# Attention stacks moved in four stages, by token half and head half, with the first chain's fills and table load placed elsewhere

### What does this kernel compute?

```python
B, L, D, H, W = (4, 512, 128, 16, 128)   # E = D // H = 8
def _L0_attn_ref(x, ...):
    xn = _ln(x, g1, b1)
    # sliding window attention, softmax over at most 128 keys, own block and the one before
    q, k, v = split(xn @ Wqkv_a + bqkv_a)
    scores = einsum('bhnre,bhnse->bhnrs', qb, kc) / sqrt(E)
    scores = where(mask, scores, -1e30)
    attn = softmax(scores)
    attn_out = heads_joined(einsum('bhnrs,bhnse->bhnre', attn, vc)) @ Wp_a + bp_a
    # linear attention on the same xn, chunks of 128
    q, k = elu(q * E ** -0.5) + 1.0001, elu(k) + 1.0001
    ssm_out = linear_attention(q, k, v) @ Wo_s + bo_s
    x1 = x + (attn_out + ssm_out) @ Wo + bo
    return x1 + gelu(_ln(x1, gm, bm) @ W1 + b1m) @ W2 + b2m
...
def _L3_attn_ref(inputs, wq, bq, wk, bk, wv, bv, wo, bo):
    q = _split_heads(inputs @ wq + bq)
    k = _split_heads(inputs @ wk + bk)
    v = _split_heads(inputs @ wv + bv)
    attn = softmax(einsum('bhqd,bhkd->bhqk', q, k) / sqrt(8))
    return joined(einsum('bhqk,bhkd->bhqd', attn, v)) @ wo + bo
...
x = x + _L0_attn_ref(_layernorm(x), ...)   # attention "a" and linear attention "s"
x = x + _L0_ffn_ref(_layernorm(x), ...)
x = x + _L1_attn_ref(_layernorm(x), ...)   # linear attention "l"
x = x + _L1_ffn_ref(_layernorm(x), ...)
x = x + _L2_attn_ref(_layernorm(x), ...)
x = x + _L2_ffn_ref(_layernorm(x), ...)
x = x + _L3_attn_ref(_layernorm(x), ...)   # attention "f"
x = x + _L3_ffn_ref(_layernorm(x), ...)
```

### What does the change do?

The stacks of both attentions go in four stages, each half of the tokens by half of the heads, and the weights' head order (HEAD_ORDER) puts the heads of a half in one block of partitions. SyncE issues four groups of rows of all stages; the other two groups are issued by GpSimd in the first two stages and by ScalarE in the last two. TensorE waits for a stage ahead of the first unit that reads it. The float32 copy of queries and keys on ScalarE is gone, and the rest is taken from PSUM on VectorE. The projections of "a" and "f" come ahead of their values, those of "s" take all tokens at once, and the values are placed in V after the third parts. ScalarE loads the table of the exponential at its start and fills half of QK_A with zeros; VectorE fills V_A; TensorE runs eight fillers on it before the first norm. The zero fill of the maxima's rows for "f" stands after "a" in GpSimd's queue.

```diff
--- before.py
+++ after.py
...
-HEAD_ORDER = np.array([h * E + e for e in range(E) for h in range(H)])
+HEAD_HALVES = 2
+HPH = H // HEAD_HALVES
+HEAD_ORDER = np.array([(HPH * part + h) * E + e for part in range(HEAD_HALVES) for e in range(E) for h in range(HPH)])
...
                 ["x_in", "own_in", "ident_in", "cf_in", "cb_in", "rows_in", "ones_in", "half_ready",
-                 "v_ready", "zero_a", "wall_L0_first", "out_done"]
+                 "v_ready", "va_ready", "zero_a", "m_zero", "wall_L0_first", "out_done"]
                 + ["wall_" + n for n in ("L0", "L1", "L2", "L3")]
...
-        WARM = {"n0m": 11, "n0f": 9, "n1": 13, "n1f": 10, "n2": 5, "n2f": 12, "n3": 12, "n3f": 6, "a.s1": 8, "f.s1": 24,
+        WARM = {"x": 8, "n0m": 11, "n0f": 9, "n1": 13, "n1f": 10, "n2": 5, "n2f": 12, "n3": 12, "n3f": 6, "a.s1": 8, "f.s1": 24,
                 "lead": 1, "s.ot": 4, "l.ot": 4, "f.ot": 2, "l.turn": 16, "g.back": 24, "spk": 2,
...
                 for i in makes(a, hf):
-                    if a == "s":
-                        pe.wait_ge(S("a.p0"), count("a", hf, i))
                     own = a == "f" and i == 0
...
             else:
+                if a == "s":
+                    for i in range(2):
+                        pe.matmul(bank(6 + i), w(lay, a + ("_wq", "_wk")[i]), NTT[:, :], start=True, stop=True
+                                  ).then_inc(S("s.qk"), 1)
+                else:
+                    for hf in range(HALVES):
+                        heads(hf)
                 for hf in range(HALVES):
-                    heads(hf)
                     values_of(hf)
...
-                v.wait_ge(S("v_ready"), 2 if a == "a" else 4)
+                v.wait_ge(S("va_ready" if a == "a" else "v_ready"), 2)
             v.tensor_copy(V[a][:, TPH * hf:TPH * (hf + 1), :, 0:E],
...
             def made(hf):
-                if a == "s":
-                    act.wait_ge(S("a.p2"), both("a", 1))
                 for i in makes(a, hf):
...
                         act.activation(dst, dst, ACT.Relu).then_inc(S("l.relu"), 1)
-                    elif a == "s":
-                        act.wait_ge(S("s.qk"), n)
-                        if i == 0:
-                            act.wait_ge(S("s.bias"), 1)
-                            bias = vec[:, 2:3]
-                        act.activation(e, src, ACT.Exp, bias=bias, scale=SCALE if i == 0 else 1.0
-                                       ).then_inc(S("s.e"), 1)
-                        act.activation(dst, src, ACT.Relu, bias=bias, scale=SCALE if i == 0 else 1.0
-                                       ).then_inc(S("s.relu"), 1)
                     else:
                         act.wait_ge(S(a + ".qk"), n)
-                        act.activation(dst, src, ACT.Identity, bias=bias).then_inc(S(a + ".f"), 1)
                         act.activation(parts_of(a, i, 0)[:, half(hf)], src, ACT.Identity, bias=bias
...
+            def made_s(i):
+                act.wait_ge(S("a.p2"), both("a", 1))
+                act.wait_ge(S("s.qk"), i + 1)
+                if i == 0:
+                    act.wait_ge(S("s.bias"), 1)
+                bias, scale = (vec[:, 2:3], SCALE) if i == 0 else (w(lay, "s_bk"), 1.0)
+                act.activation((T2, T3)[i][:, :], bank(6 + i), ACT.Exp, bias=bias, scale=scale
+                               ).then_inc(S("s.e"), 1)
+                act.activation((T0, T1)[i][:, :], bank(6 + i), ACT.Relu, bias=bias, scale=scale
+                               ).then_inc(S("s.relu"), 1)
...
                                        ).then_inc(S("l.spread_too"), 1)
+            elif a == "s":
+                for i in range(2):
+                    made_s(i)
             else:
...
                     made(hf)
-                    if a != "s":
-                        second_parts(act, a, hf)
+                    second_parts(act, a, hf)
+                stack(act, a, STAGES[a][2:], BY_OTHERS)
...
             for i in makes(a, hf):
-                src, left = ((T0, T2), (T1, T3))[i]
                 eng.wait_ge(S(a + ".p0"), count(a, hf, i))
-                eng.tensor_tensor(left[:, half(hf)], src[:, half(hf)], parts_of(a, i, 0)[:, half(hf)], ALU.subtract
-                                  ).then_inc(S(a + ".r"), 1)
+                eng.scalar_tensor_tensor(out=(T2, T3)[i][:, half(hf)], in0=hbank(2 * i + hf),
+                                         scalar=w(LAYER[a], a + ("_bq", "_bk")[i]),
+                                         in1=parts_of(a, i, 0)[:, half(hf)], op0=ALU.add, op1=ALU.subtract
+                                         ).then_inc(S(a + ".r"), 1)
...
                 dst, e = (T0, T1)[i][:, half(hf)], (T2, T3)[i][:, half(hf)]
-                g.wait_ge(S("s.e"), count("s", hf, i))
+                g.wait_ge(S("s.e"), i + 1)
                 chain(g.tensor_scalar(e, e, 1.0, LINEAR["s"][0], ALU.min, ALU.add))
-                g.wait_ge(S("s.relu"), count("s", hf, i))
+                g.wait_ge(S("s.relu"), i + 1)
                 g.tensor_tensor(dst, e, dst, ALU.add).then_inc(S("s.f"), 1)
...
                     rest(v, a, hf)
+                    third_parts(v, a, hf)
+                for hf in range(HALVES):
                     vector_v(v, a, hf)
-                    third_parts(v, a, hf)
-        BY_SYNC, BY_GPSIMD = (0, 1, 4, 5), (2, 3)
-        def stack(eng, a, hf, groups):
-            c = half(hf)
-            if a == "a" and hf == 0:
-                eng.wait_ge(S("zero_a"), 2)
-            for g in groups:
-                q, k = Q_PARTS[g], K_PARTS[g]
-                for part in sorted({q, k} if a != "f" or hf else {k}):
-                    eng.wait_ge(S(a + f".p{part}"), both(a, hf))
-                to = QK[a][stacked_rows(g), :, :, c]
-                parts = all_parts(a)[:, q:3 + k + 1:3 + k - q, c]
-                if a == "f" and hf == 0:
-                    to, parts = KS[a][stacked_rows(g), :, c], parts_of(a, 1, k)[:, c]
-                eng.dma_start(to, parts).then_inc(S(a + f".stacked{hf}" + ("" if groups is BY_SYNC else "_too")), 16)
-        def wait_stacked(eng, a, hf):
-            eng.wait_ge(S(a + f".stacked{hf}"), 16 * len(BY_SYNC))
-            eng.wait_ge(S(a + f".stacked{hf}_too"), 16 * len(BY_GPSIMD))
+        BY_SYNC, BY_OTHERS = (0, 1, 4, 5), (2, 3)
+        STAGES = {"a": ((0, 0), (0, 1), (1, 0), (1, 1)), "f": ((0, 0), (1, 0), (0, 1), (1, 1))}
+        def stack(eng, a, stages, groups):
+            for hf, part in stages:
+                c, heads = half(hf), slice(HPH * part, HPH * (part + 1))
+                of = slice(HPH * E * part, HPH * E * (part + 1))
+                if a == "a" and hf == 0:
+                    eng.wait_ge(S("zero_a"), 2)
+                for g in groups:
+                    q, k = Q_PARTS[g], K_PARTS[g]
+                    for n in sorted({q, k} if a != "f" or hf else {k}):
+                        eng.wait_ge(S(a + f".p{n}"), both(a, hf))
+                    to = QK[a][stacked_rows(g), heads, :, c]
+                    parts = all_parts(a)[of, q:3 + k + 1:3 + k - q, c]
+                    if a == "f" and hf == 0:
+                        to, parts = KS[a][stacked_rows(g), heads, c], parts_of(a, 1, k)[of, c]
+                    eng.dma_start(to, parts).then_inc(
+                        S(a + f".stacked{hf}{part}" + ("" if groups is BY_SYNC else "_too")), 16)
+        def wait_stacked(eng, a, hf, part):
+            eng.wait_ge(S(a + f".stacked{hf}{part}"), 16 * len(BY_SYNC))
+            eng.wait_ge(S(a + f".stacked{hf}{part}_too"), 16 * len(BY_OTHERS))
...
+        HEADS_COME = {"a": {n: (stage,) for n, stage in zip((0, 4, 16, 20), STAGES["a"])},
+                      "f": {0: STAGES["f"][:2], 8: STAGES["f"][2:]}}
...
-                for hf in range(HALVES):
-                    wait_stacked(act, a, hf)
+                for hf, part in STAGES[a]:
+                    wait_stacked(act, a, hf, part)
             if a == "a":
...
             pe.wait_ge(S(a + ".p0"), both(a, 1))
-            keep_warm(pe, a + ".s1", 7)
-            wait_stacked(pe, a, 0)
+            pe.wait_ge(S(a + ".r"), both(a, 1))
+            keep_warm(pe, a + ".s1", 3)
             if a == "f":
-                pe.wait_ge(S("f.m_zero"), 1)
-            if a == "a":
-                pe.wait_ge(S("s.relu"), both("s", 1))
+                pe.wait_ge(S("m_zero"), 1)
             for s, one, turn in steps(a):
-                if a == "a" and s == 0:
-                    pe.wait_ge(S("s.v_in"), HALVES)
-                if one == (ALL_UNITS // HALVES if a == "a" else 0):
-                    wait_stacked(pe, a, 1)
+                if s == 0:
+                    pe.wait_ge(S(a + ".v_in"), HALVES)
+                    if a == "a":
+                        pe.wait_ge(S("s.v_in"), HALVES)
+                if one in HEADS_COME[a]:
+                    for hf, part in HEADS_COME[a][one]:
+                        wait_stacked(pe, a, hf, part)
+                if a == "a" and turn == 0:
```

(40 more changed lines are left out.)

### What did one profiled run look like?

How to read it: one execution, slowest core, us unless ns; L and a number is a source line. 1 busy time by engine, 2 the same in 40 slices (tenths; PEclk the granted TensorE clock), 3 DMA queues, 4 the chain that set the end, 5 groups by cost and what they waited for, 6 DMA issues and landing times. The chain is left out here.

```text
span 373.4 us, 6259 instructions; the slowest of 8 cores (364.7 to 373.4 us)
## 1 busy us (share of the span) xinstructions
PE 329.7 (88%) x2351; PEld 181.6 (49%) x2351; DVE 217.1 (58%) x622; ACT 142.4 (38%) x294; POOL 78.7 (21%) x155
## 2 busy tenths in 40 slices
PE   1998999898899999889989997797987899989994
PEld 0553566464564334254654432244643355567873
DVE  7426773578446444368886854486772876164433
ACT  1631766213334212145133312142432177728540
POOL 7344876200110000040001010104232212310001
PEclk9999999989999999999999999697999999989999
DMA  8340001994000000044000000000004000000000
GB/s 199 100 115 3 3 7 24 311 343 174 0 0 1 2 0 0 0 146 173 3 2 0 0 2 0 1 0 0 2 0 127 2 2 5 3 0 2 0 0 14
DMA packets 7282, 16.47 MB, mean 44 GB/s; under 512 B 1294, under 2 KB 5438, under 8 KB 6741
## 3 DMA queue, kind: packets, MB, share of 16 engines
q0 software_dynamic: 1856, 11.75, 9.2%
q1 hardware_dynamic: 5107, 4.26, 4.3%
q10 hardware_dynamic: 290, 0.07, 0.1%
HBM read 13.12 MB, written 0.13 MB: 35 GB/s over the span
## 5 line engine op out<-in xcount | busy, mean ns | idle before, releaser
L534 PE MATMUL PS<-CB 128*128 128x512 bf16 x203 | 53.7, 396 | 4.7 <-DMA QK_A<-PARTS 2.4
L522 POOL TENSOR_TENSOR small<-small 128x2 f32<-128x2 f32 (+1 forms) x22 | 15.2, 702 | 170.3 <-DVE small L499 103.5
L976 ACT ACTIVATE PR<-PS 128x512 f32<-128x512 f32 x64 | 37.5, 596 | 18.4 <-PE PS L962 11.4
L534 PEld LDWEIGHTS PS<-CB 128*128 128x128 bf16 x203 | 20.3, 102 | 26.0 <-issue 9.9
L903 DVE TENSOR_REDUCE MX<-PS 128x1 f32<-128x512 f32 x32 | 21.1, 687 | 12.6 <-PE PS L880 11.9
L896 DVE CUSTOM_DVE_ANT_0 MASKED<-PS,CB 128x256 bf16<-128x256 f32 (+1 forms) x64 | 21.1, 388 | 8.3 <-PE PS L876 4.4
L1435 ACT ACTIVATE PR<-PS 128x512 f32<-128x512 f32 x23 | 13.6, 597 | 32.1 <-PE PS L1391 32.1
L1195 DVE TENSOR_TENSOR PR<-PS,CF 128x512 f32<-128x512 f32 x32 | 20.1, 681 | 4.9 <-PE PS L1119 4.9
L544 PE MATMUL PS<-CF,A 128*128 128x128 f32 x34 | 8.6, 334 | 15.9 <-DVE A L511 15.6
L1590 DVE TENSOR_TENSOR PR<-PR,PS 128x512 f32<-128x512 f32 x17 | 10.9, 684 | 17.4 <-PE PS L1525 17.4
L1569 ACT ACTIVATE PR<-PS,b1g,wall_L 128x256 f32<-128x256 f32 x34 | 16.8, 565 | 9.4 <-DVE PR L1590 8.6
(11 more groups left out here) (286 smaller groups left out, 648.6 us busy)
## 6 DMA issues: line engine op xcount, KB each, us to landing
into_L<-in_inL POOLq DMA_DIRECT2D x1, 2176.0 KB, 21.6
EARLY<-in_downL POOLq DMA_DIRECT2D x1, 2176.0 KB, 10.5
EARLY<-in_inL POOLq DMA_DIRECT2D x1, 1792.0 KB, 8.8
into_L<-in_inL POOLq DMA_DIRECT2D x1, 1152.0 KB, 14.7
QK_A<-BIG SPq DMA_DIRECT2D x8, 128.0 KB
wall_L<-in_wL SPq DMA_DIRECT2D x1, 905.5 KB, 9.5
EARLY<-in_downL POOLq DMA_DIRECT2D x1, 896.0 KB, 12.0
wall_L<-in_wL POOLq DMA_DIRECT2D x1, 707.0 KB, 5.2
```

The lines of the kernel that those rows point to most:

```text
L522: g.tensor_tensor(small[:, factor, ts], small[:, var, ts], small[:, 7, ts], ALU.pow).then_inc(S("norm_rstd"), 1)
L534: pe.matmul(bank(b), cb("ident"), cb("mask_k"), start=True, stop=True, skip_group_check=True)
L976: act.activation(PR[:, n % 8, :], bank(3 + n % 2), ACT.Exp, scale=SCALE).then_inc(S(a + ".exp"), 1)
```

### What were the times without the change?

| what | us |
|---|---|
| time, median of 2 runs | 382.38 (382.28 to 382.49) |
| profiled execution, its own time | 375.21 |
| span of its slowest core | 373.4 (all cores 364.7 to 373.4) |
| TensorE busy (matmul) | 329.7 (88%) |
| VectorE busy | 217.1 (58%) |
| ScalarE busy | 142.4 (38%) |
| GpSimd busy | 78.7 (21%) |

### Did it help?

The edit saved 3.6% of the run time.

| what | before | after |
|---|---|---|
| time, median of the runs made side by side, us | 379.51 (10 runs) | 364.47 (11 runs) |
| profiled execution, its own time, us | 375.21 | 363.86 |
| span of the slowest core (all cores), us | 373.4 (364.7 to 373.4) | 362.0 (355.2 to 362.0) |
| TensorE busy | 329.7 (88%) | 329.1 (91%) |
| VectorE / ScalarE / GpSimd busy | 217.1 / 142.4 / 78.7 | 211.4 / 143.1 / 75.6 |

The ratio of the times is 0.9636 (95% interval 0.9601 to 0.9672), that is 13.8 us of 379.51. Applied to the 382.38 us that stood before the prediction, it gives 368.5 us, against the 370 forecast.

What follows compares the result with a forecast made beforehand. TensorE was taken to run short of released work, both exact attentions waiting for query and key parts, DMA stacking and queued work. 382.4 - 10 (first attention) - 2.3 (last) = 370 us, 8 times in 10 between 365.5 and 375.5.

Steps and rivals of the forecast that it cites:

- 10 us for the first attention: First attention: earlier first scores save 11 us at best, less a give-back; 10 us left, range 7 to 12.
- The 18.5 us: First attention: first scores count from about 18.5 us instead of 29.61, after their stage at 16.5 and V_S fill until 18.
- The step on TensorE's pace: First attention's projections: fillers from the start should put them at the faster clock; no separate size given.
- everything between the two attentions only shifts: Stretch between first and last attention: moves earlier as a whole, with no gain or loss of its own.
- The term for the last attention, 2.3 us: Last attention: parts about 1 us earlier and half the heads to land; 2.3 us in the sum.
- half the heads need half the issuing: Last attention: only half the heads need land before the first score; with earlier parts 2.5 us, less up to 1.
- The give-back of 0.5 to 2 us: First attention: SyncE has sixteen issues instead of eight and the first row of maxima queues behind them, costing 0.5 to 2 us.
- The feared case: Both attentions: sixteen issues cost 1 us each, an attention's stages land together; time 388 us, chance of slower 0.03.

### Why the time was right and two of its terms were not

The change took 3.6% off (ratio 0.9636, interval 0.9601 to 0.9672), 13.8 us of 379.5, where 12.3 us had been forecast. The forecast sum had two terms, 10 us for the first attention and 2.3 us for the last one, and nothing in between.

**The main cause: the first attention starts earlier.** On the core that began its scores last, the first score moved from 30.1 to 20.6 us, and in the mean of the eight cores from 27.4 to 19.3. The forecast was 29.6 to 18.5, and it named the right things to take out: a table load of 1.28 us, half of a 3.47 us fill on VectorE, the copies on ScalarE. What carries most of it is the placing of the table load and the fills, with the fillers that go with them: with the old placing put back in the changed kernel, and twelve earlier fillers in place of eight, the mean first score went from 19.3 to 25.6 us, 6.3 of the 8.1 us, and the time to 369.2 us, 3.1 to 4.8 us above two variants with the new placing on the same chip. The rest, under 2 us, lies in what that run left in place (parts taken from PSUM, projections ahead of values, the waits of the first unit) and wasn't split further.

**The 18.5 us came out by another path than forecast.** The last parts of queries and keys were put five us earlier and came seven earlier (12.06 for 19.13 us). The first score was to wait for its stage, at 16.5, and for VectorE, held by a fill on GpSimd until 18. VectorE was held until 16.67 only, and TensorE met no wait for a stack: its own queue of projections and nine fillers ran without a gap up to the first score at 18.64. That this met the forecast of 18.5 to 0.1 us is luck.

**The step on TensorE's pace was half right.** It was said that fillers at the start should put the projections at the faster clock. In the kernel before, all eight cores began the projections at half pace (the lower of TensorE's two levels, 1.2 GHz against 2.4); three rose at about 17 us and five only at 24 us or later (four matmuls in 1.91 us against 1.03), with a granted clock of 1.00 all the while. That made their first score 3 to 6 us later than on the other three. In the changed kernel the fillers did what was forecast on six cores (the first eight projections in 1.97 us) and not on two (3.47 and 3.62 us), and those two set the latest first score, 20.6 us. Without the fillers all eight ran them at half pace, and the first score came 1.6 us later in the mean (20.2 to 20.8 us on seven cores, 24.3 on one); the ratio, 0.9629, wasn't apart from that of the change. So the fillers are a small part of the gain and not the reason why the long half pace is gone. Twelve of them added to the kernel before gave a ratio of 0.9959, whose interval holds 1 (0.9906 to 1.0013). With the old placing put back and twelve fillers, TensorE was at full pace at 7.9 us on seven cores, waited for the tokens, and was back at half pace for the projections on all eight, to behind 26 us on two. What the runs show is that the short chain and the full pace go together. What makes one core stay at half pace for 16 us of unbroken projections while another leaves it after 3.5 wasn't settled.

**The step "everything between the two attentions only shifts" was wrong, and it hid nearly 4 us.** The zero fill for the last attention (32 rows, 3.51 us on GpSimd) was read as idle work of an idle engine. It ran at the same time as two VectorE operations of the norm ahead of layer 2's feed-forward, SBUF to SBUF in float32, and these took 3.68 us together instead of 0.60, with TensorE waiting behind them and slower after the wait (sixteen matmuls in 5.52 us instead of 3.72). From those two operations to the last matmul of that feed-forward it took 20.1 us with the fill and 16.1 without. Put back alone in the changed kernel, it brought the 3.68 and the 20.1 us back (ratio 0.9708, 0.9641 to 0.9775, not clear of the change by itself); moved alone in the kernel before, it took the time to 0.9902 (0.9859 to 0.9946), 3.7 us. The Trainium skill, "SBUF — State Buffer", SBUF: two separate sides, says that a VectorE operation in a two-port mode and a GpSimd operation share a pair of ports, which whichever starts first holds for its whole instruction while the other fully blocks; by that, an operation that meets the fill lasts as long as the fill, and the trace agrees in length (3.68 beside 3.51 us). In order it doesn't show it: VectorE's pair is marked 0.02 us ahead of the fill. Where the change put the fill, VectorE reads PSUM, and nothing was lost: on core 3 it took 197.9 us from the first exponential to the tokens of the norm n2 before, and 197.8 after.

**The term for the last attention, 2.3 us, was twice too large.** From the last matmul of the layer before to the first score it took 16.2 to 16.6 us before (mean 16.4) and 14.8 to 15.8 after (15.3): about 1 us. The parts did come 1 us earlier. The step that failed is that half the heads need half the issuing. SyncE took 11.88 us for sixteen issues of 32 and 64 KB, 0.74 us each, where eight of 64 and 128 KB had taken 5.84, 0.73 each; a single issue has a median of 0.62 us in both. Half the size saved nothing, and eight must still go out before the first score, as before. With two stages in place of four the time was the same within the interval (0.9604, 0.9532 to 0.9677), and the last attention began about 1 us later.

**The give-back of 0.5 to 2 us in the first attention didn't come.** It had been expected that the first row of maxima would queue behind sixteen issues. On the core that was slowest, the last one ended at 22.63 us and the row was there at 22.91. It was 0.3 us from mattering. From the first score to the first second-score it took 6.3 us before and after.

So the total came out near because errors met, and that is luck. In the mean of the eight cores of one profiled execution each, the first score came 8.1 us earlier (10 forecast), the stretch from there to the last attention was 2.6 us shorter (nothing forecast; the fill is more than all of it, and the stretch ahead of it, from the norm n2 on, was 1.2 us longer, for which no cause was looked for), the way into the last attention 1.1 us shorter (2.3 forecast), and the rest 0.8 us shorter (nothing forecast), 12.6 us in all. The 0.8 us lie in the last feed-forward: its first twenty matmuls took 6.25 us on all eight cores before, and 4.69 us on six of eight after, where the granted clock stayed at 1.00. What keeps it there wasn't tested.

The feared case, 1 us for each of sixteen issues and no stage ahead of the others, rested on a misread row: the 7.93 us of SyncE's eight issues hold waits for the parts, 1.9 us of them for VectorE's. A single issue of 128 KB had a median of 0.65 us there, and one of 64 KB 0.62 us in the changed kernel, where sixteen took 12.81 us with their waits. The first score ran 4 us before the last of them had ended.

### What carries over to other kernels?

A fill on an engine that is idle is free only if it holds up nothing beside it: look at every VectorE operation of the same shape and compare the lengths; one that takes 3.68 us where its twin takes 0.60 names the culprit by its neighbour in time. Count what follows the wait too: here TensorE lost almost 1 us more behind it. On a program of several cores, compare the cores before the forecast: where they part, and on which instruction's length, tells what the slowest one can gain. And splitting a transfer doubles the time that its issues take: one of 128 KB and one of 32 KB took the same 0.6 us. Take the price of an issue from one alone; a row of several holds the waits between them.

### What was not expected of the hardware?

- In the kernel before, TensorE ran at half pace from its first matmul to as late as 29 us, busy in the whole of every 2.5 us window from 12.5 us on, while the granted clock read 1.00; on other cores of the same run it rose at 17 us. Where the rise fell differed by core and by run.
- VectorE's SBUF-to-SBUF operations on 128x128 float32 (0.60 us for two) stretched to 3.68 us beside a GpSimd fill of 3.51 us that touched only 32 partitions. Six of them took 3.02 us beside the 1.80 us fill of V_A in the first norm of the kernel before, and 1.63 us in the changed kernel, where GpSimd fills nothing then; with that fill put back on GpSimd they took 3.02 again. A fill on VectorE wasn't held: 128x4096 float32 took 3.47 us there while GpSimd filled as much in 3.51.
- A DMA issue on SyncE took the same time at any size: a median of 0.65 us at 128 KB and 0.62 at 64 KB in the first attention, and 0.62 in the last one, at 64 and 128 KB before and at 32 and 64 KB after.
